# Separate transfers for the context and the first eight weight pieces, keys and values ahead of LayerNorm, two table loads of ScalarE taken out

### What does this kernel compute?

```python
def attention(x, xf, ...):               # 112 tokens of x, 375 of the context, width 512
    h = layer_norm(x) * scale + offset
    q = (h @ wq + bq)                    # 16 heads of 128
    k, v = (xf @ wk + bk), (xf @ wv + bv)
    k, v = [k, bias_k], [v, bias_v]      # one learnt key and value more
    return x + softmax(q k^T / sqrt(128)) v @ wo + bo
x = attention(x, ctx, weights 1)         # heads 0 to 15 of the program
x = attention(x, ctx, weights 2)         # heads 16 to 31
x = x + mlp(layer_norm(x))
...                                      # a latent attention with an MLP and two more small attentions
```

### Which lines change?

The context becomes two transfers (one chunk, then three), and the first eight pieces become tensors of their own; several of those transfers are issued when an earlier one has landed. TensorE runs nine small products on the identity first and two more behind the first context chunk. The order of the steps is now keys of heads 0 and 1, first LayerNorm, all values of heads 0 to 3, bias rows, LayerNorm transposes, queries. The values of heads 4 to 7 move by one head forward. The values' first tile waits for its weights piece by piece. The scaled columns and broadcast biases go from VectorE to GpSimd and get a buffer of their own (`wide`). Of the table loads made ahead of use, the one of the square root at head 15 and the one of the exponential at the second LayerNorm go; the first one of the program is now written ahead of the context's split.

```diff
-    o = [("K", 0), ("K", 1), ("Q", 0), ("Q", 1)]
+    o = [("K", 0), ("K", 1), ("LN", 0)] + [("V", 0, t) for t in range(KT)] + [("N", 0), ("Q", 0), ("Q", 1)]
...
-        if n == 0:
-            o += [("V", 0, t) for t in range(KT)]
-        if j and (quad + 1) % (H0 // QH):
-            o.append(("V", quad + 1, j - 1))
+        ahead = j if quad == 0 else j - 1
+        if 0 <= ahead < KT and (quad + 1) % (H0 // QH):
+            o.append(("V", quad + 1, ahead))
...
-    o = [("N", 0)] + [("X",) + u for u in pieces[:QH]]
+    o = [("X",) + u for u in (pieces[0], pieces[1], ("V0", 0), ("V0", 1))]
+    after = {("K", 0): [("V0", 2), ("V0", 3)], ("V", 0, 2): pieces[2:QH],
+             ("Q", 0): [("V1", 0), ("V1", 1)], ("Q", 1): [("V1", 2), ("V1", 3)] + pieces[QH:LEAD + 2]}
...
-        if w in (("K", 0), ("K", 1)):
-            o += [("X", "V0", 2 * w[1] + i) for i in range(2)]
-        if w == ("Q", 1):
-            o += [("X",) + u for u in pieces[QH:LEAD + 2]]
-        if w[:2] == ("V", 0):
-            o += [("X", "V1", i) for i in range(w[2], PIECES if w[2] == KT - 1 else w[2] + 1)]
-        if w[0] == "R" and w[1] or w == ("V", 0, KT - 1):
-            w = ("R", 0) if w[0] == "V" else w
+        o += [("X",) + u for u in after.get(w, ())]
+        if w[0] == "R":
...
+SINGLE = 2 * PIECES
...
-    blocks = [tuple(PIECE_ORDER[i:min(i + PIECES, early)]) for i in range(0, early, PIECES)]
+    blocks = [tuple(PIECE_ORDER[i:i + 1]) for i in range(SINGLE)]
+    blocks += [tuple(PIECE_ORDER[i:min(i + PIECES, early)]) for i in range(SINGLE, early, PIECES)]
...
+LOADS = [[0], *([1 + i + j for j in range(PIECES)] for i in range(0, SINGLE, PIECES))]
+LOADS += [[i] for i in range(1 + SINGLE, len(STREAM))]
...
+                def load_context(k, n):
+                    part = slice(k * SKP, (k + n) * SKP)
+                    sp.dma_start(slot("ctxT")[:, part], d["ctxT"][:, part]).then_inc(
+                        raw_loaded[0] if k + n == C else ctx_loaded, 16)
+                def load_piece(n):
+                    i, j = 1 + n // PIECES, n % PIECES
+                    sp.dma_start(raw[i][:, j * PIECE:(j + 1) * PIECE], d[load_name(LOADS[i][j])]).then_inc(
+                        part_loaded[i, j] if (i, j) in part_loaded else raw_loaded[i], 16)
+                def load_query(n):
+                    sp.dma_start(qraw[:, n, :], d["qw"][n]).then_inc(q_loaded[n], 16)
+                load_context(0, 1)
+                load_piece(0)
+                load_context(1, C - 1)
+                sp.wait_ge(ctx_loaded, 16)
+                load_piece(1)
+                loaded(sp, ORDER[0][1:])
+                load_piece(2)
+                sp.dma_start(cols[:, :], d["cols"]).then_inc(cols_loaded, 16)
+                context_loaded(sp, 1)
+                load_piece(3)
+                loaded(sp, ORDER[1][1:])
+                load_piece(4)
+                loaded(sp, ORDER[2][1:])
+                load_piece(5)
+                loaded(sp, ORDER[3][1:])
                 sp.dma_start(x[:, :], d["x"]).then_inc(x_loaded, 16)
-                sp.dma_start(cols[:, :], d["cols"]).then_inc(cols_loaded, 16)
-                def load_queries():
-                    sp.dma_start(vrow[:, :], d["vrows"][0:1, :]).then_inc(vrow_loaded, 16)
-                    for n in range(QRING):
-                        sp.dma_start(qraw[:, n, :], d["qw"][n]).then_inc(q_loaded[n], 16)
-                after = {AT[("K0", 0)]: load_queries,
-                         AT[("V1", PIECES - 1)]: lambda: [load_row(r) for r in range(ROWSLOTS)],
+                load_query(0)
+                load_query(1)
+                load_piece(6)
+                load_piece(7)
+                sp.dma_start(vrow[:, :], d["vrows"][0:1, :]).then_inc(vrow_loaded, 16)
+                load_query(2)
...
+                def busy(n, to):
+                    for i in range(n):
+                        pe.matmul(to[:, 0:P], ident[:, :], ident[:, :], start=True, stop=True)
                 def tile_values(u, name, t):
-                    split_ready(pe, name, PIECES - 1)
                     bank_turn(pe, u)
                     for k in range(C):
+                        if t == 0:
+                            split_ready(pe, name, k)
...
+                            if k == 1:
+                                busy(2, xbank)
                             pe.wait_ge(ctx_split, k + 1)
...
+                def bias_rows():
+                    pe.wait_ge(wide_made, C + 1)
+                    for i in range(C + 1):
+                        to = xbank[0:KW, i * P:(i + 1) * P] if i < C else obank[0:KW, 0:P]
+                        pe.matmul(to, wide[:, i, :], ident[:, :], start=True, stop=True).then_inc(brow_done, 1)
                 def N(a):
+                    if a == 0:
+                        bias_rows()
                     pe.wait_ge(ln_normed, a + 1)
-                    pe.wait_ge(brow_out, 2)
                     turn(a, xn)
...
+                    else:
+                        pe.wait_ge(brow_out, 2)
...
-                pe.wait_ge(wide_made, C + 1)
-                for i in range(C + 1):
-                    to = xbank[0:KW, i * P:(i + 1) * P] if i < C else tbank[0:KW, 0:P]
-                    pe.matmul(to, wide(i), ident[:, :], start=True, stop=True).then_inc(brow_done, 1)
+                busy(9, xbank)
...
-                    prepare(ACT.Exp)
+                    if a == 0:
+                        prepare(ACT.Exp)
...
+                    if n == 1:
+                        act.wait_ge(brow_done, C + 1)
+                        nc.scalar.copy(brow[:, 0:D], xbank[0:KW, :]).then_inc(brow_out, 1)
+                        nc.scalar.copy(brow[:, D:D + P], obank[0:KW, 0:P]).then_inc(brow_out, 1)
...
-                    if n % H0 == H0 - 1:
+                    if n == NHEAD - 1:
                         prepare(ACT.Sqrt)
...
+                def context_high(k):
+                    context_loaded(act, k)
+                    nc.scalar.copy(c.high[:, k, :], slot("ctxT")[:, k * SKP:(k + 1) * SKP]).then_inc(ctx_high, 1)
                 act.wait_ge(ident_made, 1)
-                prepare(ACT.Exp)
-                act.wait_ge(brow_done, C + 1)
-                nc.scalar.copy(brow[:, 0:D], xbank[0:KW, :]).then_inc(brow_out, 1)
-                nc.scalar.copy(brow[:, D:D + P], tbank[0:KW, 0:P]).then_inc(brow_out, 1)
-                loaded(act, "ctxT")
-                for k in range(C):
-                    nc.scalar.copy(c.high[:, k, :], slot("ctxT")[:, k * SKP:(k + 1) * SKP]).then_inc(ctx_high, 1)
-                act.wait_ge(setup, 1)
-                act.wait_ge(qcols_made, QCOLS_STEPS)
+                prepare(ACT.Sqrt)
+                context_high(0)
+                high_piece(*ORDER[0][1:])
+                for k in range(1, C):
+                    context_high(k)
                 do = {"X": high_piece, "K": K, "LN": LN, "N": N, "Q": Q, "S": S, "T": T, "A": A}
-                for step in ORDER:
+                for step in ORDER[1:]:
...
-                    dve.wait_ge(w_done, H0)
-                    add_residual(0, x)
+                    if a:
+                        dve.wait_ge(w_done, H0)
+                        add_residual(0, x)
+                    else:
+                        dve.wait_ge(x_loaded, 16)
                     mean(a, x)
                     normalise(a, x)
...
+                def context_low(k):
                     dve.wait_ge(ctx_high, k + 1)
                     nc.vector.tensor_tensor(c.low[:, k, :], slot("ctxT")[:, k * SKP:(k + 1) * SKP], c.high[:, k, :],
                                             ALU.subtract).then_inc(ctx_split, 1)
+                context_low(0)
+                low_piece(*ORDER[0][1:])
+                for k in range(1, C):
+                    context_low(k)
...
+                for i, name in enumerate(("ln_s1", "ln_o1", "ln_s2", "ln_o2")):
+                    at = NORM_COLS + i * C
+                    nc.gpsimd.tensor_scalar(qcols[:, at:at + C], col(name, 0, C), float(P) ** -0.5, None, ALU.mult
+                                            ).then_inc(qcols_made, 1)
+                for a in range(2):
+                    nc.gpsimd.tensor_scalar(qcols[:, a * H0:(a + 1) * H0], col(f"bq{a + 1}", 0, H0), float(P) ** -0.5,
+                                            None, ALU.mult).then_inc(qcols_made, 1)
+                for i, kept in enumerate(("even", "odd")):
+                    at = K2_COLS + 2 * i
+                    nc.gpsimd.tensor_scalar(qcols[:, at:at + 1], col(kept), 0.25, None, ALU.mult).then_inc(qcols_made, 1)
+                    nc.gpsimd.tensor_scalar(qcols[:, at + 1:at + 2], col("l2_k"), col(kept), 0.25, ALU.mult, ALU.mult
+                                            ).then_inc(qcols_made, 1)
+                for i in range(C + 1):
+                    bias = col("l1_v", i) if i < C else col("l2_v")
```

(73 more changed lines are left out.)

### Where does the old version spend its time?

The page is one execution under the profiler, slowest core; times in us unless marked ns, Lnnn a source line. Parts: engine busy times, 40 slices in busy tenths (PEclk is TensorE's granted clock), DMA queues, the critical chain, the costliest instruction groups (busy, mean ns, idle before and its releaser), DMA issues.

```text
span 444.4 us, 8058 instructions; the slowest of 8 cores (438.8 to 444.4 us)
## 1 busy us (share of the span) xinstructions
PE 413.2 (93%) x2911; PEld 360.7 (81%) x2911; DVE 256.6 (58%) x576; ACT 228.0 (51%) x561; POOL 77.5 (17%) x127
## 2 busy tenths in 40 slices
PE   3799999999996999999999999999889989899896
PEld 2779899998995898989999889988558977666884
DVE  3566666665675565766656656555773443885321
ACT  4554554554565355544555546545673352995210
POOL 2021242231422031522314220001003001000000
PEclk9999999999997999999999999999999999999999
DMA  8998443364344053433533242898502699400200
GB/s 228 328 322 279 143 142 120 141 215 142 120 146 162 24 168 143 138 124 119 191 114 124 96 151 70 285 272 243 191 1 97 124 313 315 140 2 7 91 1 21
DMA packets 14118, 67.25 MB, mean 151 GB/s; under 512 B 1592, under 2 KB 1944, under 8 KB 7552
## 3 DMA queue, kind: packets, MB, share of 16 engines
q1 hardware_dynamic: 9634, 58.77, 40.5%
q10 hardware_dynamic: 4446, 7.97, 5.8%
HBM read 66.50 MB, written 0.23 MB: 150 GB/s over the span
## 4 chain that ended last, share of the span: by engine, by line
PE 81%; ACT 7%; DMA 5%; DVE 5%; issue 2%; SPq 0%; ACTq 0%; DVEq 0%
PE bank_proj L245 12%; PE bank_proj L247 12%; PE bank_proj L246 12%; PE bank_proj L546 6%; PE bank_o L576 5%; DMA raw<-in_block 5%; PE bank_x L245 3%; ACT ps L1000 3%; PE bank_x L246 3%; PE bank_x L247 3%; PE bank_proj L489 3%; PE bank_o L609 2%; PE bank_s L609 2%; PE bank_t L563 2%; PE bank_s L245 2%
## 5 line engine op out<-in xcount | busy, mean ns | idle before, releaser
L1094 DVE TENSOR_TENSOR piece_low<-raw,piece_high 128x512 fp32r<-128x512 f32 x100 | 70.5, 727 | 18.6 <-ACT piece_high L846 18.6
L1470 POOL TENSOR_SCALAR p<-p,rinv 112x376 f32<-112x376 f32 x32 | 39.3, 1228 | 186.5 <-DVE rinv L1187 186.5
L846 ACT CAST piece_high<-raw 128x512 fp32r<-128x512 f32 x100 | 59.0, 618 | 10.8 <-DMA raw<-in_block 10.8
L245 PE MATMUL bank_proj<-ctxT_high,piece_high 128*128 128x376 f32 (+1 forms) x144 | 50.1, 348 | 3.1 <-DVE piece_low L1094 3.1
L246 PE MATMUL bank_proj<-ctxT_low,piece_high 128*128 128x376 f32 (+1 forms) x144 | 49.7, 345 | 0.0
L247 PE MATMUL bank_proj<-ctxT_high,piece_low 128*128 128x376 f32 (+1 forms) x144 | 49.7, 345 | 0.0
L245 PE MATMUL bank_proj<-vblock_high,ctxT_high 128*126 128x512 f32 (+1 forms) x120 | 46.0, 383 | 0.0
L247 PE MATMUL bank_proj<-vblock_high,ctxT_low 128*126 128x512 f32 (+1 forms) x120 | 45.9, 383 | 0.0
L246 PE MATMUL bank_proj<-vblock_low,ctxT_high 128*126 128x512 f32 (+1 forms) x120 | 45.8, 381 | 0.0
L882 ACT ACTIVATE kT_high<-bank_proj,cols 128x375 fp32r<-128x375 f32 x32 | 18.3, 572 | 45.8 <-PE bank_proj L247 45.8
L1094 DVE TENSOR_TENSOR vblock_low<-raw,vblock_high 128x512 fp32r<-128x512 f32 x38 | 31.9, 848 | 11.5 <-ACT vblock_high L846 11.5
(11 more groups left out here) (211 smaller groups left out, 854.9 us busy)
## 6 DMA issues: line engine op xcount, KB each, us to landing
raw<-in_block SPq DMA_DIRECT2D x34, 1024.0 KB, 6.1
qraw<-in_qw ACTq DMA_DIRECT2D x29, 256.0 KB, 4.1
raw<-in_m0up SPq DMA_DIRECT2D x4, 1024.0 KB, 5.9
raw<-in_m1up SPq DMA_DIRECT2D x4, 1024.0 KB, 10.8
row<-in_rows SPq DMA_DIRECT2D x8, 224.0 KB, 15.0
raw<-in_l1q SPq DMA_DIRECT2D x1, 1024.0 KB, 7.9
raw<-in_l1kl SPq DMA_DIRECT2D x1, 1024.0 KB, 10.3
raw<-in_l1o SPq DMA_DIRECT2D x1, 1024.0 KB, 10.2
```

The source lines that it names most:

```text
L245: pe.matmul(out, sh, mh, start=first, stop=False)
L846: nc.scalar.copy(split_piece(u)[0], raw_piece(u)).then_inc(w_high, 1)
L1094: nc.vector.tensor_tensor(low, raw_piece(u), high, ALU.subtract).then_inc(w_split, 1)
L1470: nc.gpsimd.tensor_scalar(p[:, n % 2, 0:SKB], p[:, n % 2, 0:SKB], rinv[:, n % 2:n % 2 + 1], None, ALU.mult).then_inc(p_normed, 1)
```

### How long did it take before?

| what | before |
|---|---|
| time, median of 3 (lowest to highest) | 445.05 us (444.45 to 445.36) |
| profiled execution: time, span of its slowest core | 446.37 us, 444.4 us |
| spans of all cores | 438.8 to 444.4 us |
| TensorE busy | 413.2 us, 93% of the span |
| VectorE, ScalarE, GpSimd busy | 256.6, 228.0, 77.5 us |
| chain of work that ended last | TensorE 81%, ScalarE 7%, DMA 5%, VectorE 5% |
| moved by DMA | 67.25 MB, 151 GB/s on average |

### Faster or slower?

The edit saved 1.7% of the run time.

| | before | after |
|---|---|---|
| time, median (lowest to highest) | 445.21 us (444.45 to 445.52) | 437.46 us (437.27 to 437.89) |
| ratio, 95% interval | | 0.983 (0.9813 to 0.9847), 7.6 us less |
| spans of the eight cores | 438.8 to 444.4 us | 431.9 to 435.7 us |

A forecast was written before the change was run, and what follows sets the result against it. The prediction took TensorE to bound the kernel where the change acts. From 445.05 us it subtracted 6.2 for the start and 1.3 for the table loads, giving 437.5 us, range 434 to 441.

The forecast's parts named there:

- 6.2 us for the start: Start of the kernel: 7.8 us earlier first key product plus 1.4 of clock, less 1.5 and 1.5, yields 6.2 us.
- 1.3 for the loads: Second LayerNorm: shorter wait for o_low and perhaps 1 us of clock, less the exponential's own load, net 1.3 us.
- TensorE bounds the kernel and waits little once the projections run: Where the change acts: TensorE is the bound, hardly waits once the projections run, and is nearly idle before them.
- Without the load TensorE's wait of 2.76 us shrinks by 1.3 us: Second LayerNorm: without the 1.28 us table load ahead of ScalarE's splits, TensorE's wait for o_low shrinks by 1.3 us.
- With perhaps 1 us of clock: Second LayerNorm: beside the shorter wait for o_low, perhaps 1 us gained through TensorE's clock.
- The exponential's own load delays the next transposes by about 1 us: After the second LayerNorm: the exponential loads its own table and delays the layer's first transpose by about 1 us.
- The first key product starts at 6.5 us, 7.8 us earlier: Start: needing one context chunk and one piece, the first key product starts near 6.5 us, not 14.26; 7.8 us gained.
- The warming products save 1.4 us of clock: Start: nine warming products save about half of the 2.8 us that heads 0 and 1 lose to low clock, 1.4.
- Waits for pieces and features cost 1.5 us: Start: waits for pieces that arrive singly and for the features cost about 1.5 us.
- The bias products and transposes: Between values and queries: five bias products and the LayerNorm transposes, once done in idle time, cost about 1.5 us.
- The way to the slower side: Start: eight small chained transfers leave DMA engines half empty, first values end over 7 us late, table loads exposed: 446.5 us.

### Why the time was right and its reasons were not

The main cause of the gain is a table load that left. Before, ScalarE loaded the square root's table for 1.28 us at head 15, ahead of the split of a value piece. VectorE had to finish that split before three more instructions whose last made o_low, the low part of a head's output, for which TensorE waited. The wait then brought TensorE's clock down. With the loads taken out and nothing else the kernel was 4.4 us faster (ratio 0.9902); with only the one of the square root out, 4.2 us (0.9907); with the new start and both loads back, 1.9 us (0.9957). The forecast of 6.2 us for the start and 1.3 for the loads had the total right by luck.

- **TensorE bounds the kernel and waits little once the projections run: right.** It is busy for 412.8 us of 435.7, about 4.6 of them on the warming products. At the transposes of head 11, which both kernels reach with the same work done, the new start is 1.3 us ahead in the median of the cores, and 1.4 at head 15.
- **Without the load TensorE's wait of 2.76 us shrinks by 1.3 us: too small.** It shrank by 2.35 us, to 0.41. Load and trial activation put ScalarE back by 1.4 us (134.22 to 135.62). The rest, 0.9 us, looks like a collision: VectorE's split of a value piece came late enough to run beside a GpSimd instruction, and took 1.72 us instead of 0.86. The rows of the kernel before,

```profile
135.51 0.20 ACT L857 ACTIVATE spare<-ident 1x1 f32<-1x1 f32 x1
135.62 0.60 ACT L846 CAST vblock_high<-raw 128x512 fp32r<-128x512 f32 x1
...
136.17 1.26 POOL L1454 TENSOR_TENSOR v<-vrow 1x512 f32<-1x512 f32 x1
...
136.26 1.72 DVE L1094 TENSOR_TENSOR vblock_low<-raw,vblock_high 128x512 fp32r<-128x512 f32 x1 [1.86 <-ACT vblock_high L846]
...
139.02 0.32 DVE L1167 SCALAR_TENSOR_TENSOR o_low<-bank_o,cols,o_high 128x112 fp32r<-128x112 f32 x1
139.26 1.28 DVE L1094 TENSOR_TENSOR piece_low<-raw,piece_high 128x512 fp32r<-128x512 f32 x2
```

  and after:

```profile
133.40 0.86 DVE L1161 TENSOR_TENSOR vblock_low<-raw,vblock_high 128x512 fp32r<-128x512 f32 x1 [0.35 <-ACT vblock_high L905]
...
135.22 1.27 POOL L1528 TENSOR_TENSOR v<-vrow 1x512 f32<-1x512 f32 x1
...
135.54 2.11 DVE L1161 TENSOR_TENSOR piece_low<-raw,piece_high 128x512 fp32r<-128x512 f32 x2
```

  After, the same GpSimd instruction meets the two splits behind o_low instead (2.11 us in place of 1.28), where nothing waits for them at once. That the two instructions hinder each other is read from these overlaps and wasn't tried alone. The Trainium skill, "SBUF — State Buffer", section "SBUF: two separate sides", says that a VectorE instruction with two inputs in SBUF and a GpSimd one that reads SBUF exclude each other for the whole instruction, whichever starts first. By that rule the split of 136.26 waits for GpSimd until 137.43, 1.17 us; the trace agrees in that it took longer, by 0.86 us.
- **With perhaps 1 us of clock: the term of the loads that was mis-sized most.** It measured about 2.6 us at the next layer's first transposes. Behind the wait the granted clock was 0.50 from 140 to 146 us, and product after product ran at 1.2 GHz, past the LayerNorm's own wait. With eight small products put into that wait and the loads left in place the clock stayed full, and the gap between the transposes of heads 15 and 16 fell from 23.0 us in the median to 20.3, the kernel by 2.0 us (1.4 to 2.7).
- **The exponential's own load delays the next transposes by about 1 us: it was 0.4 us.** With that load made early again the same gap was 18.0 instead of 18.4 us. The load began at 149.66 us, before the maximum was ready at 150.55, and ended 0.4 us behind it. The loads' sum is then 2.35 + 2.6 - 0.4 = 4.55 us, and the gap shows 4.6.
- **The first key product starts at 6.5 us, 7.8 us earlier: right**, 6.37 us, 7.9 earlier.
- **The warming products save 1.4 us of clock: failed on five of eight cores.** The nine products do raise the clock: on the profiled core the first key products follow at the full pace. But the second context chunk came 2.0 us after the two products meant to bridge to it, and the clock fell to half until about 15.4 us on the profiled core. The keys' last 21 products took 6.35 us (9.63 to 15.98) where 0.17 us each makes 3.6: 2.7 us lost, as much as before.
- **Waits for pieces and features cost 1.5 us: they cost 4.8 us.** Nothing of the key work runs between 7.0 and 9.6 us (2.6), the queries wait 1.15 us for the features, and until the first transposes three short waits with their restarts add 1.6 us; a wait of 1.0 us ahead of the first scores fell to 0.4. The bias products and transposes took 1.65 us (24.32 to 25.97), 1.5 were forecast. The start's sum is then 7.9 - 1.65 - 4.8 = 1.5 us, and head 11 shows 1.3 between the slowest core of each kernel. The three cores whose clock stayed up are 3.0 to 3.6 us ahead of the old median there, still not 6.2.
- **The way to the slower side, that eight small transfers one behind the other leave the DMA engines half empty and the first values end over 7 us late: half of it came.** The first values ended at 24.3 us where the forecast's own terms make 20.3 (6.5 for the start, 5.5 for the keys, 8.3 for 36 products of 0.23 us). The DMA engines were not half empty, though: 0.82 busy from 8 to 17 us.
- So the start was put 4.3 to 4.9 us too high (6.2 against 1.9 in time and 1.3 at head 11) and the loads 3.1 us too low (1.3 against 4.4). The two errors nearly cancelled. About 1.3 us of the 7.6 are left, no more than the intervals. In the profiled executions the slowest core needed 285.2 us behind head 16 before and 282.5 after, the median core 282.0 and 281.7. That one core of the kernel before waited 1.8 us in the second MLP (after: 0.3 at most), and its clock fell behind the wait:

```profile
364.00:369.00 5.00, 4.22 (x12) 0.66 1.03 319
```

  Such waits come and go: 1.1 to 1.8 us on three cores before, 1.2 to 1.7 on three of the new kernel with more products in its start, up to 2.9 in all on a core of the old kernel with the wait at head 15 filled. Whether the change made them rarer was not isolated.
- Keeping the clock up in the start too, with ten small products behind the first context chunk in place of two, brought the first query from 23.8 to 27.7 us to 24.0 to 24.8 on seven of eight cores and head 11 forward by 1.1 us in the median, and yet the kernel took 437.57 us (0.9816, 0.9791 to 0.9842). One core of each pair ended some 3 us behind the other, as in the kernel before on that chip. No gain from a full clock in the start can be told from noise; what holds the slower cores, beyond the waits of up to 1.9 us in the start and 1.7 us in the second MLP that the profile shows, stays open.

### What carries over to other kernels?

A table load made ahead of its use helps only where its engine would wait; here the same 1.28 us stood in a chain at head 15 and, some 5 us later, just ahead of the deviation that needs the table, in idle time. Price a wait of TensorE with the clock behind it: here 2.8 us of wait cost another 2.6 us through slow products. And when a change has two parts, compare a mark both kernels pass on all cores before crediting either: a right total doesn't show that its terms are right.

### What was not expected of the hardware?

- An automatic table load can begin while its activation still waits for its input: 138.19 us against 140.75. So it can hide by itself, in whole as here or in part as the exponential's did (0.4 us left of 1.28). The Trainium skill, "ScalarE: Activation LUTs", section "What ACT_TABLE_LOAD costs", gives 1283 ns for the load and 1380 ns more for draining. The load agrees (1.28 us). The draining is not seen here: the load of the kernel before that starts at 134.22 us ends at 135.50, and the next activation starts at 135.51. The measurement decides.
- The same program's first idle stretch lowered the clock on five cores and left it on three (0.69 and 0.84 against 1.00 over 6 to 17 us).
- The recorded clock can be wrong at the start of a trace. In the kernel before it reads 1.00 from 12 to 20 us, while the key products take 0.52 us each until 20.1 us and 0.34 from then on; from 144 to 146 us, where it reads 0.50, such products take 0.52 us. There the duration of like products tells the level.
- On one of the chips the granted clock was 0.81 on several cores at once, a level between the usual two: with ten products from 17 to 24 us on core 0, and until 32 us on core 4. The Trainium skill, "TensorE: Matmul & The Clock Gate", section "Seeing it yourself", describes a peak-current limit that takes a whole die to 13/16 of full clock once a third core on it starts dense matmuls, and that holds while the load lasts. The value and the reach over a die agree; here it held for 7 to 15 us at a time while TensorE stayed busy, and not on every chip.
